# Mixture-of-experts kernel on one core: one read for both row numbers of a unit, down sums in 128 columns, units in five lists, results fetched into dead buffers

## The chip, the cores and the metric

One core of a Trainium2 chip runs the kernel. The metric is device time in microseconds (us), the median of the runs shown. Engines are named as in the profile: PE (TensorE) for matmuls, PEld its weight loads, DVE (VectorE), ACT (ScalarE), POOL (GpSimd), SP (SyncE, which here only reads registers and issues DMAs). A "q" behind an engine's name means its sequencer.

## The reference

Two residual layers on x of 8 batches x 1024 tokens x 128 values. The first is a small graph layer that touches only the first 25 tokens of each batch. The second is a mixture of eight experts, and nearly all the time goes there:

```python
logits = xt @ Wr + br                       # 8192 tokens, 8 experts
top_p, top_idx = top_k(softmax(logits), 2)
weights = top_p / top_p.sum(-1)
xn = (xt - mu) * rsqrt(var + eps)
xe = xn * ln_g[e] + ln_b[e]
h  = gelu(xe @ W1[e] + b1[e])               # 128 -> 512
y  = h @ W2[e] + b2[e]                      # 512 -> 128
out = x + sum over the two chosen experts of weight * y
```

## The kernel before, in words

Each token goes through its two chosen experts only. The kernel sorts the 16384 (token, expert) pairs into one region of rows per expert in DRAM (`pool`), works through the regions in units of 256 rows, scatters each result row to its token's place in DRAM (`picked`), and at the end adds the two results of each token.

**Routing.** The tokens come in eight tiles of 1024. For each tile PE, ACT and DVE work out logits, the two experts and the row numbers, and POOL sends the rows to `pool` with indirect DMAs (L515), 16 for a tile. After the last tile DVE works out a table of units (L1030 to L1054): 71 units, for each the first row in `pool` and the offsets of its expert's weights and biases. PE turns the table onto one partition and DVE copies it to `unit_t`. Units made only of rows of the first seven tiles come first (49 of them), so that the work can start before the last tile's rows have landed; the rest follow. Those are two lists of eight experts each.

**Unit loop.** All engines run the same loop, six units in a pass (`unit_loop`, L330); the first two passes and the last are written out, the others are loops on registers. Unit u goes through:

- SP (`load`, L430): reads the unit's row number from `unit_t` into a register (L431), waits until the buffer is free, issues the transposing DMA of 256 rows to `bT` (L439), then reads the row number of unit u-3 in the same way (`load_ids`, L446) and issues the DMA of that unit's token numbers to `kept` (L451). `sp.value_load` with bounds also checks the value in the sequencer. Units 4 to 11 also issue a padding DMA each (`pad`, L426 and L427). There are six buffers of each kind.
- PE (`up`, L1287): for each of four chunks of the hidden layer three matmuls of 256 columns (the weights and the rows are each split into two f16 parts). Then `down` of unit u-2 (L1300): for each chunk and each half of 128 rows, a wide matmul of 256 columns (both parts of W2 against the high part of h, L1314) and a narrow one of 128 (high part of W2, low part of h, L1319). The wide one leaves two sums of 128 columns side by side in PSUM.
- ACT (`gelus`): four gelus (L680), then the high f16 part of half of h (L688).
- DVE (`units`, L1109): first sum and bias of unit u-3 (`output_first`, L1098), the high part of the other half of h (`first_parts`, L1070), the second sum of unit u-3 (`output_second`, L1105), the low parts (`second_parts`, L1079).
- POOL (`store`, L558): two indirect DMAs that scatter 128 result rows each (L565).

Each engine runs its list in order; the links are semaphores. `up` of unit u waits for `split_done` of unit u-3 and for its rows.

**Ending.** After the loop SP waits until all units are stored (`all_stored`), then fetches the results of the eight tiles (`fetch`, L464), 1 MB each in two halves, into four buffers that lie over the unit buffers. ACT scales the second result of each token (L703), DVE adds the scaled first (L1138) and the second (L1143), half a tile at a time, and SP writes each half out (L473) and then fetches a half of the tile four further on.

Of the kernel before, what the change touches and what calls it, by code (L numbers as in the profile page):

```python
# [19 lines left out]
ALU = mybir.AluOpType  # L20
# [43 lines left out]
def build(nc, x, adj, gW1, gb1, gW2, gb2, fusion, Wr, br, ln_g, ln_b, W1, b1, W2, b2,  # L64
# [14 lines left out]
    CAP = N + UNIT  # L79

# [3 lines left out]
    V = 2 * E  # L84
# [7 lines left out]
    NS = S // P  # L92
    LAST = NS - 1
# [10 lines left out]
    with ExitStack() as ctx:  # L104
# [69 lines left out]
        runs_i = sb("runs_i", [P, 2, E], I32)  # L174
        runs = sb("runs", [P, 2, E])
        upto = sb("upto", [P, 1 + V])
        before = sb("before", [P, V])
# [6 lines left out]
        unit_row, unit_w, unit_b, unit_d = (unit_t[:, i, 0:NU] for i in range(4))  # L184
# [132 lines left out]
        y_in = [sem(f"y_in{k}") for k in range(YB)]  # L317
# [47 lines left out]

        def all_stored(eng):
            for k in range(UNROLL):
                eng.wait_ge(stored[k], 16 * HALVES * (PASSES + (k < REST)))

        @block.sync  # L370
        def _(sp):
# [89 lines left out]
            half = [slice(h * B // 2, (h + 1) * B // 2) for h in range(2)]  # L461

            def fetch(g, h):
                sp.dma_start(yb[:, g % YB, half[h], :], picked_tiles[tile_of(g)][:, half[h], :]  # L464
                             ).then_inc(y_in[g % YB] if h else x_in[g], 16)
# [115 lines left out]
        def _(act):  # L581
# [112 lines left out]
            for g in range(NS):  # L694
                for h in range(2):
                    if h:
                        act.wait_ge(y_in[g % YB], 16 * (g // YB + 1))
                    else:
                        act.wait_ge(x_in[g], 32)
                    for b in range(h * B // 2, (h + 1) * B // 2):  # L700
                        n = g * B + b
                        y = yb[:, g % YB, b, D:2 * D]
# [4 lines left out]
        def _(ve):  # L707
# [43 lines left out]
            ve.wait_ge(ranks_consts, 5)  # L751
            ve.memset(e_step[:, :], 1.0)
            ve.memset(upto[:, 0:1], 0.0)
            ve.memset(before[:, 0:E], 0.0)
# [4 lines left out]
            ve.memset(e_step[:, E - 1:E], -float(E - 1))  # L759
# [271 lines left out]
            after(ve.tensor_tensor(runs_i[:, :, :], base[:, HEAD:NS + 1:NS - HEAD, :], less[:, :, :], ALU.subtract))  # L1031
            after(ve.tensor_scalar(runs_i[:, :, :], runs_i[:, :, :], UNIT.bit_length() - 1, None, ALU.logical_shift_right))
            after(ve.tensor_copy(runs[:, :, :], runs_i[:, :, :]))
            after(ve.tensor_tensor_scan(upto[:, 1:1 + E], ones[:, 0:E], runs[:, 0, :], 0.0, ALU.mult, ALU.add))
            after(ve.tensor_scalar(upto[:, 1:1 + E], upto[:, 1:1 + E], float(EARLY), None, ALU.min))
            after(ve.tensor_tensor(before[:, E:V], upto[:, 1:1 + E], upto[:, 0:E], ALU.subtract))
            after(ve.tensor_tensor(runs[:, 1, :], runs[:, 1, :], before[:, E:V], ALU.subtract))
            after(ve.tensor_tensor_scan(upto[:, 1 + E:1 + V], ones[:, 0:E], runs[:, 1, :], float(EARLY), ALU.mult, ALU.add))
            after(ve.tensor_tensor(shift[:, :], before[:, :], upto[:, 0:V], ALU.subtract))
# [328 lines left out]
```

## Time and profile before

| what | value |
|---|---|
| device time, three runs | 478.76, 480.02, 480.81 us (median 480.02) |
| profiled execution | 479.14 us, of which the trace's span is 477.4 us |
| PE / PEld busy | 307.7 / 249.1 us |
| DVE busy | 343.6 us |
| ACT busy | 293.8 us |
| POOL busy | 272.8 us |
| DMA | 51.16 MB, mean 107 GB/s |
| first fetch of results (L464) issued | 439.54 us |
| a half tile's fetch, issue to landing, median of 16 | 6.5 us |
| granted TensorE clock, mean | 0.848 |

Busy times are sums over stages that have different limits: routing to about 184 us, the unit loop from there to about 440 us, the ending after it. SP has no busy time in the profile, since all that it does counts as sequencer work; it is seen in the chain of waits and in the timeline of its DMA issues. In the chain, "issue" is time in which nothing shown held the engine up, as between two instructions of a sequencer. A matmul's shown duration is longer than its share of the engine, since matmuls are pipelined: the distance from start to start tells what one costs.

### The profile page before, as it was taken

Reading aid. Unit: us, or ns where it says so; the run is one execution under the profiler, and the core shown is the slowest. Engines: PE = TensorE matmul, PEld = TensorE weight load, DVE = VectorE, ACT = ScalarE, POOL = GpSimd, SP = SyncE. Lnnn points to the kernel's source line nnn. Section 1 sums busy time; section 2 is a strip of 40 time slices with the busy share of each in tenths; the row PEclk is TensorE's granted clock in tenths of the full one; section 3 lists DMA queues with packets and bytes.
Section 4 is the critical chain, followed back from the end, with each engine's and each line's share of the span. In section 5 each row is a group of like instructions: output and inputs, shape, how many; then the busy total and the mean of one; then the engine's idle time right before and its main releaser. Section 6 shows DMA issues by size and latency. Waiting matters only on the chain.

```text
span 477.4 us, 10115 instructions
## 1 busy us (share of the span) xinstructions
PE 307.7 (64%) x2442; PEld 249.1 (52%) x2443; DVE 343.6 (72%) x818; ACT 293.8 (62%) x607; POOL 272.8 (57%) x302
## 2 busy tenths in 40 slices
PE   1355259995790512867799888988888888891000
PEld 0344156974760401745688676766767667671000
DVE  6666687260685981756869888889888888892895
ACT  2477457279104711954868877877878787780763
POOL 2034777777777777675447656556555565665000
PEclk9999999666755555988989999999999999997555
DMA  6896111111111114454333333333333333331999
GB/s 173 238 304 202 52 56 48 54 50 56 48 53 58 46 50 128 92 106 100 80 73 93 78 83 73 82 88 72 83 80 76 67 77 64 68 72 23 353 372 318
DMA packets 101953, 51.16 MB, mean 107 GB/s; under 512 B 64332, under 2 KB 96538, under 8 KB 101926
## 3 DMA queue, kind: packets, MB, share of 16 engines
q1 hardware_dynamic: 93286, 33.99, 28.8%
q0 software_dynamic: 8640, 16.87, 11.2%
q8 instruction: 10, 0.16, 0.1%
q14 instruction: 17, 0.14, 0.1%
HBM read 19.18 MB, written 23.14 MB: 89 GB/s over the span
## 4 chain that ended last, share of the span: by engine, by line
SPq 42%; POOL 24%; issue 17%; DVE 7%; DMA 6%; PE 1%; ACT 1%; POOLq 0%; DVEq 0%; ACTq 0%
POOL pool L515 23%; SPq L439 19%; SPq L431 7%; SPq L446 7%; SPq L451 7%; DMA shared<-picked 2%; DVE res L1138 2%; DMA pool<-rows,pos 2%; DVE res L1143 1%; DVE stats L854 1%; DMA res<-in_x_dram 1%; SPq L426 1%; SPq L427 1%; PE bank L1202 1%; DMA shared<-pool 1%
## 5 line engine op out<-in xcount | busy, mean ns | idle before, releaser
L565 POOL DMA_INDIRECT picked<-shared,kept x142 | 139.7, 984 | 94.2 <-DVE shared L1105 50.8
L680 ACT ACTIVATE hidden<-hidden,b1T,scl 128x256 f32<-128x256 f32 x284 | 135.3, 537 | 57.2 <-PE hidden L1296 56.9
L515 POOL DMA_INDIRECT pool<-rows,pos x128 | 128.9, 1007 | 64.3 <-issue 37.2
L1296 PE MATMUL hidden<-shared,w1p 128*128 128x256 f16 x852 | 113.0, 281 | 43.2 <-DMA shared<-pool 38.8
L1296 PEld LDWEIGHTS hidden<-shared,w1p 128*128 x852 | 77.8, 100 | 73.3 <-issue 62.6
L1314 PE MATMUL bank<-w2p,shared 128*128 x568 | 107.8, 276 | 2.4 <-DVE shared L1079 2.4
L1319 PE MATMUL bank<-w2p,shared 128*128 x568 | 91.9, 222 | 0.0
L1079 DVE SCALAR_TENSOR_TENSOR shared<-hidden,scl,shared 128x1024 f16<-128x1024 f32 x71 | 90.6, 1275 | 0.3
L1070 DVE TENSOR_SCALAR shared<-hidden,scl 128x512 f16<-128x512 f32 x71 | 53.2, 750 | 18.6 <-ACT hidden L680 12.0
L1314 PEld LDWEIGHTS bank<-w2p,shared 128*128 128x128 f16 x568 | 56.4, 99 | 9.3 <-issue 3.0
L1202 PE MATMUL bank<-ident,xt 128*128 128x128 f32 x64 | 22.8, 460 | 57.8 <-ACT xt L607 57.8
L1098 DVE SCALAR_TENSOR_TENSOR shared<-bank,scl,xtT 128x256 f32<-128x256 f32 x71 | 34.2, 482 | 35.4 <-PE bank L1314 33.3
L1319 PEld LDWEIGHTS bank<-w2p,shared 128*128 128x128 f16 x568 | 56.4, 99 | 2.1
L688 ACT ACTIVATE shared<-hidden,scl 128x512 f16<-128x512 f32 x71 | 48.8, 687 | 6.7
L1202 PEld LDWEIGHTS bank<-ident,xt 128*128 128x128 f32 x64 | 12.0, 193 | 67.3 <-issue 60.2
L703 ACT ACTIVATE shared<-shared,gate 128x128 f32<-128x128 f32 x64 | 20.4, 390 | 22.4 <-DMA shared<-picked 22.3
L1105 DVE SCALAR_TENSOR_TENSOR shared<-bank,scl,shared 128x256 f32<-128x256 f32 x71 | 33.7, 475 | 0.1
L1211 PE MATMUL hidden<-wr_sb,xtT 128*128 128x8 f32 x128 | 29.6, 362 | 2.2 <-ACT xtT L616 2.0
L1211 PEld LDWEIGHTS hidden<-wr_sb,xtT 128*128 128x128 f32 x128 | 28.4, 328 | 3.4 <-ACT xtT L616 2.3
L908 DVE TENSOR_TENSOR base<-hidden,base 128x8 f32<-128x8 f32 x8 | 1.3, 166 | 37.6 <-PE hidden L1222 37.5
L602 ACT ACTIVATE norm<-norm 128x16 f32<-128x16 f32 x8 | 1.7, 216 | 39.4 <-DVE norm L866 39.4
L607 ACT ACTIVATE xt<-res,norm 128x128 f32<-128x128 f32 x60 | 23.9, 480 | 1.9 <-DVE norm L874 1.9
(191 smaller groups left out, 326.2 us busy)
## 6 DMA issues: line engine op xcount, KB each, us to landing
shared<-picked SPq DMA_DIRECT2D x16, 512.0 KB, 6.5
res<-in_x_dram SPq DMA_DIRECT2D x8, 512.0 KB, 5.8
out_dram<-res SPq DMA_DIRECT2D x16, 256.0 KB, 6.0
picked<-shared,kept POOLq DMA_INDIRECT x142
w1f<-in_L_ffn_W_dram SPq DMA_DIRECT2D x1, 2048.0 KB, 11.6
w2f<-in_L_ffn_W_dram SPq DMA_DIRECT2D x4, 512.0 KB, 10.8
pool<-rows,pos POOLq DMA_INDIRECT x128, 2.3
shared<-in_L_gnn_W_dram SPq DMA_DIRECT2D x2, 640.0 KB
```

The lines of the kernel that those rows point to most:

```text
L439: sp.dma_start_transpose(bT[:, k], pool[bass.ds(row, UNIT), 0:D].bitcast(F16)).then_inc(bT_in[k], 16)
L515: po.indirect_dma_start(pool, bass.IndirectOffsetOnAxis(ap=pos[:, g, b, which:which + 1], axis=0), rows[:, g, b, :], None).then_inc(landed ...
L565: po.indirect_dma_start(picked, bass.IndirectOffsetOnAxis(ap=kept[:, n, a:a + 1], axis=0), ob[:, n, a, :], None, bounds_check=2 * N - 1, o ...
L680: ins = act.activation(hidden[k % 3][:, c * UNIT:(c + 1) * UNIT], hidden[k % 3][:, c * UNIT:(c + 1) * UNIT], ACT.Gelu, bias=b1T[:, bass.ds ...
L688: act.activation(hp[:, k % 3, 0, 0:HSPLIT], hidden[k % 3][:, 0:HSPLIT], ACT.Copy, scale=scl[:, 1:2]).then_inc(hi_done[k], 1)
L1070: ve.tensor_scalar(hp[:, n % 3, 0, HSPLIT:], hidden[n % 3][:, HSPLIT:], scl[:, 1:2], None, ALU.mult).then_inc(halfway[n], 1)
L1079: ve.scalar_tensor_tensor(hp[:, n % 3, 1, :], hidden[n % 3][:, :], scl[:, 1:2], hp[:, n % 3, 0, :], ALU.mult, ALU.subtract).then_inc(split ...
L1202: mm = pe.transpose(bank[4 + h][:, (b % 4) * P:(b % 4 + 1) * P], xt[:, g % 2, b, :], ident[:, :])
L1211: mm = pe.matmul(bank[6][:, b * E:(b + 1) * E], xtT[:, b * P:(b + 1) * P], wr_sb[:, :], start=True, stop=True)
L1296: mm = pe.matmul(o, w1p[:, bass.ds(w + (2 * c + wa) * P, P)], bT[:, k, xa, :], start=(m == 0), stop=(m == 2))
L1314: return pe.matmul(o[:, a * UNIT:(a + 1) * UNIT], hp[:, n % 3, 0, s], w2p[:, bass.ds(w + 2 * c * P, 2 * P)], start=(c == 0 and a == 0), st ...
L1319: return pe.matmul(o[:, a * UNIT:a * UNIT + P], hp[:, n % 3, 1, s], w2p[:, bass.ds(w + 2 * c * P, P)], start=False, stop=False)
```

## The change

- **One read.** DVE writes a second table `unit_rows`, with the row numbers of units u and u-3 beside each other. SP reads both with one instruction (`both_rows`), and the new call names a reason to leave out the check of the value.
- **Down sums.** `down` now has three matmuls of 128 columns for each chunk and half, all into the same 128 columns of PSUM. So one DVE instruction (`output`) in place of two takes the result out, and `second_parts` directly follows `first_parts`.
- **Five lists.** The table's lists are now: units done after seven tiles that hold rows of the first six; other units done after seven tiles (49 in these two); the remaining ones with rows of the first six tiles; with rows of the first seven; the rest. After 57 units (`MOST`) the results of tiles 0 to 5 are complete, after 63 (`ALL_BUT_ONE`) those of tile 6. (Tiles are counted in the kernel's order; six here are the tiles g = 0 to 5.)
- **Fetches.** Each tile's results get a place of their own, in buffers that are dead by then (`w1f`, `w2f`, `rows`). SP fetches tiles 0 to 6 as the stored units allow, between the last units' token numbers, and tile 7 after the last unit. ACT and DVE still start on them only after their last unit.

```diff
+    LISTS = 5
+    V = LISTS * E
+    MOST = EARLY + E
+    ALL_BUT_ONE = (2 * LAST * (S // (S // P)) * B + E * (UNIT - 1)) // UNIT
+        unit_rows = sb("unit_rows", [1, P, 4], I32)
-        YB = 4
-        take = carver(SHARED)
-        yb = take(YB * B * 2 * D).rearrange("p (k b w) -> p k b w", k=YB, b=B)
+        free = [w1f[:, :], w2f[:, :], rows[:, :, :, :].rearrange("p n b w -> p (n b w)")]
+        Y = B * 2 * D
+        yb = [free[min(g // 2, 2)][:, (g % 2 + 2 * (g // 6)) * Y:(g % 2 + 2 * (g // 6) + 1) * Y].rearrange("p (b w) -> p b w", b=B)
+              for g in range(NS)]
...
+            def both_rows(u):
+                _, pair = nc.values_load_multi_w_load_instructions(
+                    unit_rows[0:1, bass.ds(u, 1), 0:2].rearrange("o u r -> o (u r)"), engines=[mybir.EngineType.SP], min_val=0,
+                    max_val=E * CAP, skip_runtime_bounds_check_because=TABLE_MIN)
+                return pair
             def load(u, k, done):
-                row = sp.value_load(unit_row[0:1, bass.ds(u, 1)], min_val=0, max_val=E * CAP)
+                row, row_back = both_rows(u)
...
-                    load_ids(u - IDS_LAG, k, IDS_LAG, done)
-            def load_ids(u, k, lag, done):
+                    load_ids(row_back, k, IDS_LAG, done)
+            def load_ids(row, k, lag, done):
                 n = slot(k, lag)
-                row = sp.value_load(unit_row[0:1, bass.ds(u, 1)], min_val=0, max_val=E * CAP)
...
+            def fetch(g):
+                for h in range(2):
+                    sp.dma_start(yb[g][:, half[h], :], picked_tiles[tile_of(g)][:, half[h], :]
+                                 ).then_inc(last_in if h and g == LAST else x_in[g], 16)
+            def stored_below(n):
+                for k in range(UNROLL):
+                    sp.wait_ge(stored[k], 16 * HALVES * len(range(k, n, UNROLL)))
+            stored_below(MOST)
+            fetch(0)
+            fetch(1)
             for lag in range(IDS_LAG, 0, -1):
-                load_ids(NU - lag, REST, lag, at_end)
-            all_stored(sp)
-            for g in range(YB):
-                for h in range(2):
-                    fetch(g, h)
+                load_ids(both_rows(NU + IDS_LAG - lag)[1], REST, lag, at_end)
+                fetch(2 + IDS_LAG - lag)
+            fetch(2 + IDS_LAG)
+            stored_below(ALL_BUT_ONE)
+            fetch(LAST - 1)
+            stored_below(NU)
+            fetch(LAST)
             for g in range(NS):
                 for h in range(2):
                     sp.wait_ge(summed, 2 * g + h + 1)
                     sp.dma_start(out_tiles[tile_of(g)][:, half[h], :], res[:, g, half[h], :]).then_inc(out_sent, 16)
-                    if g + YB < NS:
-                        fetch(g + YB, h)
...
+            ve.tensor_copy(done_by[:, 5, :], runs[:, 3, :])
+            after(ve.tensor_tensor(counts[:, 0:E], runs[:, 0, :], runs[:, 1, :], ALU.min))
+            after(ve.tensor_tensor_scan(firsts[:, 1:1 + E], ones[:, 0:E], counts[:, 0:E], 0.0, ALU.mult, ALU.add))
...
+            after(ve.tensor_tensor(done_by[:, 3:5, :], runs[:, 1:3, :], done_by[:, 2:3, :].to_broadcast([P, 2, E]), ALU.max))
+            after(ve.tensor_tensor(counts[:, :], flat[:, E:V + E], flat[:, 0:V], ALU.subtract))
+            after(ve.tensor_tensor_scan(upto[:, 1:1 + V], ones[:, 0:V], counts[:, :], 0.0, ALU.mult, ALU.add))
...
+            ve.tensor_copy(unit_rows[0:1, 0:NU, 0], bank[7][0:1, 0:NU])
+            ve.tensor_copy(unit_rows[0:1, IDS_LAG:NU + IDS_LAG, 1], bank[7][0:1, 0:NU])
             tell(ve.tensor_copy(unit_t[0:1, :, :], bank[7][0:1, :].rearrange("p (i u) -> p i u", i=4)), table_ready)
...
-                ve.wait_ge(halfway[n], done(k, lag, 2, 1))
+                ve.wait_ge(halfway[n], done(k, lag))
...
-                ve.scalar_tensor_tensor(to, first, scl[:, 4:5], bias, ALU.mult, ALU.add).then_inc(halfway[n], 1)
-            def output_second(k, lag, done):
-                n = slot(k, lag)
-                ve.wait_ge(halfway[n], done(k, lag, 2))
-                _, second, to = output(n)
-                ve.scalar_tensor_tensor(to, second, scl[:, 4:5], to, ALU.mult, ALU.add).then_inc(evacuated[n], 1)
+                sums = bank[4 + n % 2][:, 0:UNIT].rearrange("p (a d) -> p a d", a=HALVES)
+                ve.scalar_tensor_tensor(ob[:, n, :, :], sums, scl[:, 4:5], bias, ALU.mult, ALU.add).then_inc(evacuated[n], 1)
...
-                        if c == 0:
-                            wide()
-                            narrow()
-                        else:
-                            narrow()
-                            mm = wide()
+                        to = o[:, a * P:(a + 1) * P]
+                        pe.matmul(to, hp[:, n % 3, 1, s], w2p[:, bass.ds(w + 2 * c * P, P)],
+                                  start=(c == 0 and a == 0), stop=False)
+                        for part in range(2):
+                            mm = pe.matmul(to, hp[:, n % 3, 0, s], w2p[:, bass.ds(w + (2 * c + part) * P, P)], start=False,
+                                           stop=(part == 1 and c == HC - 1 and a == HALVES - 1))
```

## Rows read from the trace of the kernel before

**Rows 1.** Page, chain that ended last: share of the span by engine.
```profile
SPq 42%; POOL 24%; issue 17%; DVE 7%; DMA 6%; PE 1%; ACT 1%; POOLq 0%; DVEq 0%; ACTq 0%
```

**Rows 2.** Chain of waits at unit 0: start us, us, what.
```profile
184.45 0.03 SPq L418
```

**Rows 3.** Chain of waits, one unit on SP: same columns.
```profile
303.34 1.22 SPq L439
...
304.60 0.27 SPq L446
...
305.16 0.05 SPq L451
...
306.12 0.16 SPq L431
...
306.39 0.05 SPq L439
...
306.48 1.24 SPq L439
```

**Rows 4.** Waits of the whole span: us in total, times, longest us.
```profile
PE hidden L1296 <- DMA shared<-pool: 38.8, 46, 8.9
```

**Rows 5.** Timeline of PE, starts of `up` of units 12, 14, 19, 70.
```profile
233.87 0.39 PE L1296 MATMUL hidden<-shared,w1p 128*128 128x256 f16 x2
...
243.66 1.48 PE L1296 MATMUL hidden<-shared,w1p 128*128 128x256 f16 x12
...
257.34 0.94 PE L1296 MATMUL hidden<-shared,w1p 128*128 128x256 f16 x7
...
425.19 0.28 PE L1296 MATMUL hidden<-shared,w1p 128*128 128x256 f16 x1 [0.29 <-DMA shared<-pool]
```

**Rows 6.** Timeline of SP's DMA issues, one unit with a padding DMA.
```profile
210.10 1.24 SPq L439 DMA_TRANSPOSE shared<-pool  x1
...
214.36 1.23 SPq L439 DMA_TRANSPOSE shared<-pool  x1
```

**Rows 7.** Ending: us, PE, PEld, DVE, ACT, POOL busy, PEclk, DMA share, GB/s.
```profile
440.00:477.40 37.40, 0.00 (x0) 0.00 (x0) 28.22 (x80) 20.43 (x64) 0.00 (x0) 0.50 1.05 337
```

**Rows 8.** Source lines L431 (SP), L1284 (PE): ns min/median/max, first and last start.
```profile
L431 SPq SEQ_ASSERT  x71: 18/18/37, 181.2 to 422.2; - x71
...
L1284 PEldq TENSOR_LOAD <-unit_t x93: 297/303/554, 180.1 to 423.3; - x93
```

**Rows 9.** Timeline of PE inside one `down`: narrow twice, wide, narrow, wide.
```profile
304.92 0.27 PE L1319 MATMUL bank<-w2p,shared 128*128 x2
305.03 0.27 PE L1314 MATMUL bank<-w2p,shared 128*128 x1
...
305.20 0.27 PE L1314 MATMUL bank<-w2p,shared 128*128 x1
```

**Rows 10.** Page, group of the narrow matmuls' weight loads.
```profile
L1319 PEld LDWEIGHTS bank<-w2p,shared 128*128 128x128 f16 x568 | 56.4, 99 | 2.1
```

**Rows 11.** Timeline of PEld in the routing: eight loads.
```profile
172.37 0.40 PEld L1222 LDWEIGHTS hidden<-onehot,ones 128*128 128x128 bf16 x8
```

**Rows 12.** Timeline of DVE, the second sum of one unit.
```profile
250.59 0.48 DVE L1105 SCALAR_TENSOR_TENSOR shared<-bank,scl,shared 128x256 f32<-128x256 f32 x1
```

**Rows 13.** Timeline of DVE while the table is made.
```profile
176.08 0.17 DVE L1038 TENSOR_TENSOR_SCAN upto<-ones,runs 128x8 f32<-128x8 f32 x1
176.29 0.18 DVE L1039 TENSOR_TENSOR shift<-before,upto 128x16 f32<-128x16 f32 x1
```

**Rows 14.** Timeline of DVE in the ending; first the last unit's first sum.
```profile
432.96 0.48 DVE L1098 SCALAR_TENSOR_TENSOR shared<-bank,scl,xtT 128x256 f32<-128x256 f32 x1 [0.90 <-PE bank L1314]
...
452.31 1.13 DVE L1138 SCALAR_TENSOR_TENSOR res<-shared,gate,res 128x128 f32<-128x128 f32 x4
...
454.08 1.13 DVE L1138 SCALAR_TENSOR_TENSOR res<-shared,gate,res 128x128 f32<-128x128 f32 x4
...
472.42 0.69 DVE L1143 TENSOR_TENSOR res<-res,shared 128x512 f32<-128x512 f32 x1 [0.24 <-ACT shared L703]
```

More of the change, by code:

```diff
@@ L173, in build @@
         ct_i = sb("ct_i", [1, E], I32)
-        runs_i = sb("runs_i", [P, 2, E], I32)
-        runs = sb("runs", [P, 2, E])
+        runs_i = sb("runs_i", [P, 4, E], I32)
+        runs = sb("runs", [P, 4, E])
+        firsts = sb("firsts", [P, 1 + 2 * E])
+        done_by = sb("done_by", [P, LISTS + 1, E])
+        counts = sb("counts", [P, V])
         upto = sb("upto", [P, 1 + V])
-        before = sb("before", [P, V])
         origin = sb("origin", [P, V + 1])
@@ L183, in build @@
         unit_t = sb("unit_t", [1, 4, P], I32)
-        unit_row, unit_w, unit_b, unit_d = (unit_t[:, i, 0:NU] for i in range(4))
+        unit_w, unit_b, unit_d = (unit_t[:, i, 0:NU] for i in range(1, 4))
+        unit_rows = sb("unit_rows", [1, P, 4], I32)
         gx = sb("gx", [P, HALF, D])
@@ L316, in build @@
         stored = [sem(f"stored{k}") for k in range(NB)]
-        y_in = [sem(f"y_in{k}") for k in range(YB)]
+        last_in = sem("last_in")
         scaled = sem("scaled")
@@ L455, in _ @@
             unit_loop(sp, load, mid=EARLY_PASSES, between=all_sent)
-            for lag in range(IDS_LAG, 0, -1):
-                load_ids(NU - lag, REST, lag, at_end)
-            all_stored(sp)
[L461 to L465, printed above, removed]
-            for g in range(YB):
-                for h in range(2):
-                    fetch(g, h)
+            half = [slice(h * B // 2, (h + 1) * B // 2) for h in range(2)]
+            def fetch(g):
[8 more added lines that the diff above has]
+            fetch(1)
+            for lag in range(IDS_LAG, 0, -1):
+                load_ids(both_rows(NU + IDS_LAG - lag)[1], REST, lag, at_end)
[5 more added lines that the diff above has]
+            fetch(LAST)
             for g in range(NS):
@@ L751, in _ @@
             ve.wait_ge(ranks_consts, 5)
+            ve.memset(unit_rows[0:1, :, :], 0)
             ve.memset(e_step[:, :], 1.0)
             ve.memset(upto[:, 0:1], 0.0)
[L754 removed]
+            ve.memset(firsts[:, 0:1], 0.0)
+            ve.memset(done_by[:, 0, :], 0.0)
             ve.memset(origin[:, V:V + 1], float(2 ** 20))
@@ L1033, in _ @@
             after(ve.tensor_copy(runs[:, :, :], runs_i[:, :, :]))
[L1034 to L1038, printed above, removed]
@@ L1039, in _ @@
-            after(ve.tensor_tensor(shift[:, :], before[:, :], upto[:, 0:V], ALU.subtract))
-            for i in range(2):
-                ins = ve.scalar_tensor_tensor(origin[:, i * E:(i + 1) * E], shift[:, i * E:(i + 1) * E], float(UNIT),
-                                              e_start[:, :], ALU.mult, ALU.add)
-            after(ins)
+            ve.tensor_copy(done_by[:, 5, :], runs[:, 3, :])
+            after(ve.tensor_tensor(counts[:, 0:E], runs[:, 0, :], runs[:, 1, :], ALU.min))
@@ new lines, in _ @@
+            after(ve.tensor_tensor_scan(firsts[:, 1:1 + E], ones[:, 0:E], counts[:, 0:E], 0.0, ALU.mult, ALU.add))
+            after(ve.tensor_scalar(firsts[:, 1:1 + E], firsts[:, 1:1 + E], float(EARLY), None, ALU.min))
+            after(ve.tensor_tensor(done_by[:, 1, :], firsts[:, 1:1 + E], firsts[:, 0:E], ALU.subtract))
+            after(ve.tensor_tensor(counts[:, 0:E], runs[:, 0, :], done_by[:, 1, :], ALU.subtract))
+            after(ve.tensor_tensor_scan(counts[:, E:2 * E], ones[:, 0:E], counts[:, 0:E], 0.0, ALU.mult, ALU.add))
@@ L1110, in units @@
                 if done(k, 3) is not None:
-                    output_first(u, k, 3, done)
+                    output(u, k, 3, done)
                 if done(k, 1) is not None:
                     first_parts(k, 1, done)
-                if done(k, 3) is not None:
-                    output_second(k, 3, done)
                 if done(k, 1) is not None:
@@ L1311, in down @@
                         s = slice(c * UNIT + a * P, c * UNIT + (a + 1) * P)
-                        def wide():
-                            return pe.matmul(o[:, a * UNIT:(a + 1) * UNIT], hp[:, n % 3, 0, s],
-                                             w2p[:, bass.ds(w + 2 * c * P, 2 * P)], start=(c == 0 and a == 0),
-                                             stop=(c == HC - 1 and a == HALVES - 1))
-                        def narrow():
-                            return pe.matmul(o[:, a * UNIT:a * UNIT + P], hp[:, n % 3, 1, s],
-                                             w2p[:, bass.ds(w + 2 * c * P, P)], start=False, stop=False)
-                        if c == 0:
-                            wide()
-                            narrow()
-                        else:
-                            narrow()
-                            mm = wide()
+                        to = o[:, a * P:(a + 1) * P]
[4 more added lines that the diff above has]
+                                           stop=(part == 1 and c == HC - 1 and a == HALVES - 1))
                 mm.then_inc(down_done[n], 1)
```

48 lines of the change are left out of this document (26 added, 22 removed).

## The prediction

> **What bounds the kernel now.** Read the chain of waits first: SP's sequencer holds 42% of the span and pure issue time another 17%, while PE, ACT and DVE together hold under a tenth [rows 1]. POOL's 24% belongs to the routing, which ends at 184.45 [rows 2]; the change leaves POOL alone there. So the question is what SP does in the unit loop. Following the chain through one unit [rows 3], SP issues the transpose of unit u at 303.34 (1.22 us of sequencer time), reads the row number of unit u-3 from 304.60, issues the token numbers from 305.16, reads and checks its next row number, and issues the next transpose at 306.48. Nothing in it is a wait: SP works 3.14 us for this unit without a gap.
>
> Then look at who waits for SP: PE waited for the transposed rows 46 times [rows 4]. The starts of `up` give the pace [rows 5]: from unit 12 (233.87) to unit 70 (425.19) 191.3 us, 3.30 a unit. The same rows hold the second bound. From unit 14 (243.66) to unit 19 (257.34) PE was catching up and shows no wait for rows at either end, and five units took 13.68, 2.74 each. PE, ACT, DVE and POOL all had to do their part of those units, so none of them needs much more than 2.74. SP is slower than the rest by 0.56 a unit.
>
> Two more stretches count. In units 4 to 11 a padding DMA is added and SP takes 4.26 [rows 6]. In the ending, from 440 to the end, the DMA engines are full (share 1.05, 337 GB/s) while DVE works 28.2 of 37.4 us [rows 7]: the 8.4 MB of results and 4.2 MB of output bound it.
>
> **The change part by part.**
>
> *One read.* The whole read of L446 goes, 304.60 to 305.16, 0.56 us, and with it one check. The check of L431 goes too, from 306.12 to 306.39, 0.27, if the new call emits none. I expect that: PE's read, written with the same reason, shows its load and no SEQ_ASSERT, where SP's line has one per unit [rows 8]. That is 0.83 a unit. Unknown is what the second word costs: nothing, or another load of 0.30 [rows 8]. I take nothing, as one instruction carries both. SP then needs 3.30 - 0.83 = 2.47 a unit (2.77 with the second load), so it stops being the bound, and SP runs ahead until its buffers are full. What is late next is the group of engines at 2.74.
>
> *Down sums on PE.* Columns are unchanged: 8 x (256 + 128) before, 24 x 128 after. Two narrow matmuls in a row start 0.11 apart in sum (304.92 to 305.03), and a wide with a narrow takes 0.17 (305.03 to 305.20), so 128 columns cost 0.055 [rows 9]. 24 x 0.055 = 1.32, as before. The unknown is whether a stream of nothing but small ones, each with its own weight load, holds that pitch: the rows show two in a row, not 24. Lower bound 0.055; upper bound 0.099, the duration of one load [rows 10], if loads stop overlapping. I take 0.055, because eight loads of 128 columns in the routing took 0.40 in all, 0.05 each [rows 11], so loads overlap. The Trainium skill, page "TensorE: Matmul & The Clock Gate", section "Back-to-back issue gap", speaks against it: it gives about 81 ns a matmul for a sustained stream of load and matmul pairs at 128 columns. By that the unit would be 24 x 0.026 = 0.62 longer and the whole 464; the two narrow ones at 0.055 disagree, but they are only two.
>
> *One output instruction on DVE.* L1105, 0.48 a unit [rows 12], goes. DVE was in step with the others in units 14 to 19 with it, so this opens slack on DVE and moves nothing by itself while PE's 1.32 + 1.32 for `up` and `down` and ACT's gelus stay: the pace is between 2.64 (PE's columns alone) and 2.95 (jitter between engines that now all lie close). I take the measured 2.74. `second_parts` now waits for the write of `first_parts` with nothing between; queued behind it is only the next unit's `output`, and the freed 0.48 covers the wait.
>
> *The first units.* Units 1 to 3 lose a check each (0.27), units 4 to 12 a read and a check (0.83): 0.8 + 7.5 = 8.3 us earlier at unit 12, all of it on SP's path.
>
> *The table.* Between the last ranks and the table stand 17 dependent DVE operations where there were 10, at 0.21 each (176.08 to 176.29) [rows 13]: 1.5, with two more copies and longer lists about 2.0. SP had checked unit 0's row at 181.2 [rows 8] and then waited for the sent rows until 184.45 [rows 2]. So 3.2 us of slack hide it; beyond that it would cost its excess, once. The larger memsets at the start lie ahead of DVE's first wait for x. The order of the lists changes neither the number of units nor what one costs.
>
> *The ending.* Before, from PE's start of unit 70 to the end: 477.4 - 425.19 = 52.2. After: the last result is out with the first sum, 432.96 + 0.48 = 433.44 [rows 14], 8.25 behind that start. Then DVE adds 16 halves; where it isn't held up, one takes 1.77 (452.31 to 454.08): 28.3. The last half's write stays as it was, from the end of the last sum (472.42 + 0.69) to 477.4: 4.3. Together 40.8, so 11.4 less. It needs the fetches out of the way: a tile is 1.05 MB, 3.1 at 337 GB/s. Tile g is wanted at 8.25 + 3.5 g. SP's last row check, just ahead of unit 70's transpose, comes at 422.2 even now [rows 8], 3 before that `up`; a first fetch from there, with the page's 6.5 to landing, puts tile g at about 3.5 + 3.1 (g + 1), in time for each. Tile 7 waits for the last store, 439.5 - 425.2 = 14 in (the first fetch before), plus 6.5, and is wanted at 33. The new waits of SP for stored units stand ahead of the token numbers of units 68 to 70, for which POOL waits: but a unit is stored 14 us, some five units, after its `up`, so when unit 70's transpose is out units up to about 64 are stored, and the waits for 57 and 63 are met. Those token numbers also stand behind up to five tiles in SP's queue, up to 15.5 us; the last store has 12 us to spare before it delays tile 7, and SP runs ahead by then, so I cost both at nothing. With the DMA wait gone, DVE becomes the bound of the ending. Nothing of ACT's is late: its 20.4 us [rows 7] are fewer than DVE's.
>
> *Sum*, against the profiled execution's 479.14: - 8.3 (first units) - 58 x 0.56 = 32.5 (loop) - 11.4 (ending) = 426.9. The median of the runs is 0.9 above that execution, so 428.
>
> **The rivals.**
>
> *The checks stay.* If both values are checked, only one load goes: 0.56 - 0.27 = 0.29 a unit. SP stays the bound at 3.01: 479.14 - 9 x 0.29 - 58 x 0.29 - 11.4 + 0.9 = 449. Against it: PE's line. 8 in 100.
>
> *PE is paced by instructions, not columns.* 16 matmuls now take 1.32, 0.083 each; at that pace 24 take 1.98 and a unit 3.40. Then the loop gains nothing (58 x 0.10 = 5.8 lost) and the first units and the ending remain: 479.14 - 8.3 + 5.8 - 11.4 + 0.9 = 466. For it: no long run of small matmuls stands in the trace. Against it: the pair at 0.11. 7 in 100. The Trainium skill's figure of 81 ns, from the section named above, would put it here as well.
>
> *Slower: each weight load stands in front of its matmul.* In `down`, at 0.099 for each of 24 [rows 10], a unit grows by 24 x 0.044 = 1.06 to 3.80, and 58 x 0.50 = 29.0 is lost: 479.14 - 8.3 + 29.0 - 11.4 + 0.9 = 488. It decides from where it eats the other gains, 19.7 / 58 = 0.34 a unit over 3.30, that is from 0.093 a matmul. For it: narrow ones have stood beside wide ones so far, under which a load can hide. Against it: the eight loads in 0.40. 6 in 100.
>
> *The read saves nothing* (two loads and two checks under one name): only the ending gains, 479.14 - 11.4 + 0.9 = 469. 4 in 100.
>
> **How the numbers follow.** 70 in 100 for the forecast; its own range is 422 to 444 (2.64 to 2.95 a unit, and at the upper end a third off the ending's gain). 5 in 100 are left for what I don't see. The range that holds 8 in 10 reaches over the rival with checks and leaves a few us on the near side, 419 to 456. Faster by over 0.5% (about what a measurement of this kernel can tell from no change): 92 in 100, all cases but the slower one and part of the unseen; within 0.5% 2; slower 6.
>
> **What would show it.** SP's chain: no L446 read, no SEQ_ASSERT on its row reads, and SP waiting for `up_done` or for stored units in the loop; PE's starts from unit 12 to 70 at about 2.74; the matmuls of `down` 0.055 apart; DVE's L1098 successor alone per unit; unit 0's transpose still released at about 184.5 by the sent rows; DVE adding its 16 halves without a gap over 0.2 from the last unit on, and the DMA share of the ending well under 1. It would be wrong if PE's starts are still 3.3 apart, or if DVE waits for fetched tiles at the end.

## The result, and the profile after

The changed kernel takes 437.05 us (median of 434.87 to 440.43, four runs), the kernel before beside it 480.41: a ratio of 0.911, interval 0.904 to 0.918. The forecast was 428; the range holds the time, and 9 us of the expected gain are missing. The profiled execution took 435.82 with a span of 434.1, so everything below is against 435.82 and 479.14.

Where it went is read in three stretches, by the starts of `up` in TensorE's timeline. All kernels of this section stand in one table, since the stretches tell the experiments apart as well. The lead is the time from the issue of unit 70's transpose to its `up`, the ending the time from that `up` to the end of the span.

| kernel | median us | up(0) | up(12) | up(70) | us a unit, 12 to 70 | lead | ending |
|---|---|---|---|---|---|---|---|
| before | 480.4 | 188.1 | 233.9 | 425.2 | 3.30 | 2.9 | 52.2 |
| the change | 437.05 | 190.5 | 230.7 | 394.8 | 2.83 | 10.8 | 39.3 |
| two checked reads | 478.0 | 188.0 | 234.9 | 434.6 | 3.44 | 4.4 | 41.8 |
| two plain reads | 442.2 | 188.6 | 229.5 | 397.1 | 2.89 | 3.3 | 43.6 |
| wide down products | 430.7 | 189.2 | 227.3 | 385.9 | 2.73 | 4.8 | 41.9 |
| fetches last | 449.1 | 190.5 | 228.9 | 393.4 | 2.84 | 10.8 | 53.2 |
| TensorE in a straight line | 439.0 | 189.5 | 230.5 | 397.6 | 2.88 | 4.0 | 41.4 |
| the same, old reads | 436.95 | 188.9 | 227.9 | 393.9 | 2.86 | 5.1 | 41.3 |
| pads early | 430.9 | 191.9 | 224.8 | 389.2 | 2.84 | 10.7 | 39.3 |
| straight line, pads early | 432.2 | 192.4 | 225.1 | 390.4 | 2.85 | 5.1 | 40.2 |
| offsets carried | 430.6 | 190.1 | 229.3 | 387.1 | 2.72 | 5.0 | 41.3 |
| wide, pads, one word a unit | 420.4 | 191.4 | 223.6 | 377.3 | 2.65 | 8.5 | 40.1 |
| carried, pads, one word a unit | 421.1 | 191.5 | 224.0 | 379.3 | 2.68 | 10.5 | 39.3 |

Terms of the sum, forecast and found: up to unit 12, 8.3 and 3.2; the loop 58 x 0.56 = 32.5 and 27.2 (0.47 a unit); the ending 11.4 and 12.9. 479.14 - 3.2 - 27.2 - 12.9 = 435.8. The first two terms fell short by 5.1 and 5.3; the ending gave 1.5 more than forecast and hides part of that.

The chain of the changed kernel by engine, from its page, answers [rows 1]:

```profile
PE 42%; POOL 26%; issue 12%; DVE 8%; SPq 5%; DMA 4%; ACT 2%; ACTq 0%; DVEq 0%; POOLq 0%
```

Its waits of PE for the transposed rows (us in total, times, longest) answer [rows 4]:

```profile
PE hidden L1314 <- DMA shared<-pool: 10.4, 2, 7.2
```

SP's sequencer fell from 42% to 5% and PE took its place. Where PE waited 46 times for rows, two waits are left, both in the first units. In the loop PE is the bound; SP's lead over it grows from 5.7 us at unit 12 to 10.8 at unit 70.

Inside one pass of six units, the timeline of PE in the changed kernel (against [rows 5]): first three plain units of one pass, then the turn of the loop in a later one (units 30 to 32).

```profile
236.99 1.47 PE L1314 MATMUL hidden<-shared,w1p 128*128 128x256 f16 x12
239.64 1.47 PE L1314 MATMUL hidden<-shared,w1p 128*128 128x256 f16 x12
242.29 1.47 PE L1314 MATMUL hidden<-shared,w1p 128*128 128x256 f16 x12
...
281.63 0.83 PE L1314 MATMUL hidden<-shared,w1p 128*128 128x256 f16 x6
282.64 0.83 PE L1314 MATMUL hidden<-shared,w1p 128*128 128x256 f16 x6 [0.19 <-issue]
...
283.86 0.28 PE L1335 MATMUL bank<-w2p,shared 128*128 x2
284.12 0.23 PE L1332 MATMUL bank<-w2p,shared 128*128 x1
...
284.82 1.74 PE L1314 MATMUL hidden<-shared,w1p 128*128 128x256 f16 x12
...
286.96 0.27 PE L1335 MATMUL bank<-w2p,shared 128*128 x2
287.21 0.23 PE L1332 MATMUL bank<-w2p,shared 128*128 x1
...
287.94 0.27 PE L1314 MATMUL hidden<-shared,w1p 128*128 128x256 f16 x1
```

A plain unit takes 2.65: PE's columns alone, nothing between. At the turn a unit starts at 281.63, the next at 284.82 (3.19) and 287.94 (3.12). The idle time lies in the middle of each `up` (the `issue` mark, and 1.74 for 12 products where a plain unit shows 1.47), and between 283.86 and 284.12 and between 286.96 and 287.21 in the middle of each `down`. These are four of the five places at which the sequencer reads a weight offset in these two units. About 1.05 us a pass is lost at the turn, 0.18 a unit: the distance from 2.65 to 2.83.

The first units: SP's DMA issues in the timeline (against [rows 6]),

```profile
210.65 0.37 SPq L431 DMA_DIRECT2D pool<-fill  x1
211.16 1.24 SPq L450 DMA_TRANSPOSE shared<-pool  x1
...
214.86 1.26 SPq L450 DMA_TRANSPOSE shared<-pool  x1
```

the `up` of units 7, 8 and 9 in PE's timeline,

```profile
210.86 1.80 PE L1314 MATMUL hidden<-shared,w1p 128*128 128x256 f16 x12
...
217.30 2.74 PE L1314 MATMUL hidden<-shared,w1p 128*128 128x256 f16 x12 [3.17 <-DMA shared<-pool]
...
222.39 1.83 PE L1314 MATMUL hidden<-shared,w1p 128*128 128x256 f16 x12
```

and the same stretch by busy times (columns as in [rows 7]):

```profile
207.00:214.00 7.00, 6.54 (x79) 4.98 (x76) 5.64 (x7) 5.56 (x12) 5.25 (x6) 1.00 0.55 125
214.00:226.00 12.00, 8.82 (x81) 7.62 (x79) 5.19 (x7) 5.63 (x12) 8.07 (x9) 0.72 0.52 111
```

With a pad in it a unit of SP takes 3.70 (211.16 to 214.86), where PE needs 2.65. By unit 8 PE has used up SP's lead: the unit's transpose is issued at 211.16, its rows are awaited until 217.30, and PE stands idle for 3.17. The granted clock of the stretch is 0.72: unit 8 runs at the lower of the clock's two levels, 1.2 GHz (its `up` takes 2.74, where a plain one takes 1.47), and the next `up` starts 5.09 later.

The ending, in the same columns (against [rows 7]):

```profile
397.00:434.06 37.06, 3.57 (x59) 3.11 (x56) 32.05 (x86) 21.15 (x68) 7.98 (x8) 0.64 0.89 270
```

DVE's timeline in it, the last unit's sum, the first two halves and the last instruction (against [rows 14]):

```profile
402.42 0.48 DVE L1124 SCALAR_TENSOR_TENSOR shared<-bank,scl,xtT 128x256 f32<-128x256 f32 x1 [1.44 <-PE bank L1335]
402.82 1.13 DVE L1156 SCALAR_TENSOR_TENSOR res<-w1f,gate,res 128x128 f32<-128x128 f32 x4
...
404.60 1.13 DVE L1156 SCALAR_TENSOR_TENSOR res<-w1f,gate,res 128x128 f32<-128x128 f32 x4
...
430.64 0.69 DVE L1161 TENSOR_TENSOR res<-res,rows 128x512 f32<-128x512 f32 x1
```

The only wait for a fetched result after up(70), from the waits of that stretch:

```profile
ACT rows L722 <- DMA rows<-picked: 0.7, 3, 0.3
```

DVE goes from the last unit's sum into the first result with no gap and adds 16 halves 1.78 apart, 402.8 to 431.3. The fetches stay ahead of it. VectorE is the bound there, as forecast.

### The profile page after: what moved, and what is told of

Same layout as the page of the kernel before. It is cut to its first block, busy times and chain, and to the rows that moved or that the text cites. A ratio compares the mean times of both kernels' runs of the same rounds, so it can differ in the third digit from the quotient of the medians.

```text
span 434.1 us, 11094 instructions
## 1 busy us (share of the span) xinstructions
PE 304.6 (70%) x3010; PEld 261.0 (60%) x3011; DVE 321.6 (74%) x759; ACT 291.4 (67%) x607; POOL 276.1 (64%) x302
## 4 chain that ended last, share of the span: by engine, by line
PE 42%; POOL 26%; issue 12%; DVE 8%; SPq 5%; DMA 4%; ACT 2%; ACTq 0%; DVEq 0%; POOLq 0%
POOL pool L532 26%; PE hidden L1314 20%; PE bank L1335 13%; PE bank L1332 7%; DVE res L1156 4%; SPq L450 2%; DMA pool<-rows,pos 2%; DMA shared<-pool 1%; DVE stats L875 1%; SPq L436 1%; DMA res<-in_x_dram 1%; PE bank L1220 1%; SPq L461 1%; ACT hidden L697 1%; SPq L430 1%
## 5 line engine op out<-in xcount | busy, mean ns | idle before, releaser
L532 POOL DMA_INDIRECT pool<-rows,pos x128 | 132.0, 1031 | 64.2 <-issue 37.2
L1314 PE MATMUL hidden<-shared,w1p 128*128 128x256 f16 x852 | 112.3, 280 | 13.4 <-DMA shared<-pool 10.4
L1335 PE MATMUL bank<-w2p,shared 128*128 x1136 | 106.8, 220 | 0.0
L1332 PE MATMUL bank<-w2p,shared 128*128 x568 | 101.7, 221 | 2.3 <-DVE shared L1110 2.2
L1314 PEld LDWEIGHTS hidden<-shared,w1p 128*128 x852 | 79.8, 100 | 31.3 <-issue 20.7
L1335 PEld LDWEIGHTS bank<-w2p,shared 128*128 128x128 f16 x1136 | 88.6, 99 | 1.2
L1101 DVE TENSOR_SCALAR shared<-hidden,scl 128x512 f16<-128x512 f32 x71 | 53.2, 750 | 14.8 <-ACT hidden L697 9.6
L1332 PEld LDWEIGHTS bank<-w2p,shared 128*128 128x128 f16 x568 | 55.9, 98 | 7.1 <-issue 5.3
L929 DVE TENSOR_TENSOR base<-hidden,base 128x8 f32<-128x8 f32 x8 | 1.3, 167 | 40.1 <-PE hidden L1240 40.1
L660 ACT ACTIVATE w1p<-w1f,scl 128x4096 f16<-128x4096 f32 x1 | 3.7, 3707 | 28.7 <-DVE scl L967 28.7
L875 DVE BATCH_NORM_STATS2 stats<-res 128x6 f32<-128x128 f32 x64 | 16.4, 283 | 1.7 <-DMA res<-in_x_dram 1.7
## 6 DMA issues: line engine op xcount, KB each, us to landing
w1f<-in_L_ffn_W_dram SPq DMA_DIRECT2D x1, 2048.0 KB, 10.8
```

The lines of the kernel that those rows point to most:

```text
L532: po.indirect_dma_start(pool, bass.IndirectOffsetOnAxis(ap=pos[:, g, b, which:which + 1], axis=0), rows[:, g, b, :], None).then_inc(landed ...
L1101: ve.tensor_scalar(hp[:, n % 3, 0, HSPLIT:], hidden[n % 3][:, HSPLIT:], scl[:, 1:2], None, ALU.mult).then_inc(halfway[n], 1)
L1314: mm = pe.matmul(o, w1p[:, bass.ds(w + (2 * c + wa) * P, P)], bT[:, k, xa, :], start=(m == 0), stop=(m == 2))
L1332: pe.matmul(to, hp[:, n % 3, 1, s], w2p[:, bass.ds(w + 2 * c * P, P)], start=(c == 0 and a == 0), stop=False)
L1335: mm = pe.matmul(to, hp[:, n % 3, 0, s], w2p[:, bass.ds(w + (2 * c + part) * P, P)], start=False, stop=(part == 1 and c == HC - 1 and a == ...
```

## The experiments

**Which part took SP out of the way.** Two kernels change the read alone.

```
-    _, pair = values_load_multi(unit_rows[u, 0:2], unchecked)
+    pair = value_load(unit_rows[u, 0]), value_load(unit_rows[u, 1])      # checked
```

> The changed kernel with the two row numbers of a unit read one by one and each read kept its bounds check, as in the kernel before; five lists, 128-column down products and early fetches stay. Theory A (the loop was bound by SyncE, and the read and its checks are what took it off): SyncE needs 3.2 to 3.3 us a unit again where PE needs 2.83, so unit 12 to unit 70 takes 58 x 3.25 = 188 us instead of 164, the units with a pad 4.2 instead of 3.7 each (8 x 0.5 = +4): about 437 + 24 + 4 = 465 us. Rival B (TensorE's cheaper down products and VectorE's single output brought the gain of the loop, the reads were hidden): under 443 us.

Measured 478.0, ratio 0.996 [0.992, 1.000]: A's direction, but 13 us above its number. With this one edit next to nothing is left of the change: the ending still gains 10.4, and the loop loses 8.3. A unit is 3.44, not 3.25, and not the 3.30 of the kernel before. The rows of the read line show a part that had not been counted:

```profile
L436 SPq FUSED_REGOPS  x247: 46/152/187, 183.3 to 442.9; - x124
L436 SPq TENSOR_LOAD <-unit_rows x148: 261/283/483, 182.8 to 442.6; - x148
L436 SPq SEQ_ASSERT  x148: 18/18/37, 183.5 to 443.1; - x148
```

Beside the check's register operation (0.15) and assert most reads in the loop have an address operation of their own, 0.05 and its gap of 0.04 (247 register operations for 148 checks). In the kernel before, the second read of a unit had one in half of the loop's 54 units:

```profile
L446 SPq FUSED_REGOPS  x98: 46/152/160, 193.1 to 427.4; - x98
```

That makes some 0.04 a unit; where the rest of the 0.14 over the kernel before comes from is open.

```
+    pair = values_load(unit_rows[u, 0], unchecked), values_load(unit_rows[u, 1], unchecked)
```

> The changed kernel with two separate one-word reads without a check in the place of the one two-word read. Theory A (a read of two words takes 0.48 to 0.58 us where one word takes 0.27 to 0.30, so the second word costs as much as a second read, and all that was saved is the two checks): SyncE stays at 2.65 to 2.75 us a unit, time 437 us within 2 us. Rival B (the joint read saves a read's fixed time of about 0.27 us and the slack of SyncE against TensorE's 2.83 is only 0.13): SyncE 2.95 a unit, 58 x 0.12 = +7 us and +2 in the units with pads: 446 us.

Measured 442.2, ratio 0.920 [0.912, 0.927]: between A and B. SP needs 2.89 a unit, and so does the loop. A read of one word takes 0.28, the joint read of two 0.49, as the rows of both kernels show (two plain reads first, then the change):

```profile
L436 SPq TENSOR_LOAD <-unit_rows x142: 262/278/487, 182.8 to 405.9; - x142
```

```profile
L436 SPq TENSOR_LOAD <-unit_rows x74: 476/492/699, 184.8 to 397.6; - x74
```

The second word costs 0.21, a second read 0.28 plus its address operation. So dropping the two checks brought some 36 us (478.0 to 442.2), and the joint read some 5 (442.2 to 437.05). The second is small for its noise: the intervals of the two ratios overlap, and the traces have 3.6 of it in the loop.

**What the 128-column products do.**

```
-    matmul(to, lo, w[128]); matmul(to, hi, w[128]); matmul(to, hi, w_low[128])
+    wide (256 columns, hi) and narrow (128 columns, lo) in turn; two output instructions
```

> The changed kernel with the down products of the kernel before (256 and 128 columns in turn, four addresses a unit in place of eight) and VectorE's two output instructions a unit. Theory A (once SyncE is out of the way VectorE would be the bound: 2.78 us busy a unit in the kernel before and four gaps between instructions, about 2.95 to 3.05): 58 x 0.17 = +10 us: about 447 us. Rival B (TensorE's sequencer is what holds the loop at 2.83, four addresses fewer at 0.11 to 0.12 us shorten the turn of the loop by about 0.5 us in two units of six, and VectorE keeps up): 58 x (2.83 - 2.70) = -8 us: 430 us. Rival C (neither): 437.

Measured 430.7, ratio 0.898 [0.892, 0.905]: rival B's number. This part of the change costs about 6 us. The two forms need the same time of PE's array, 2.63 and 2.65 a plain unit, but the narrow form needs eight addresses where the wide one needs four, in register operations of `down` that follow each other 0.11 to 0.13 apart. They eat the lead of PE's sequencer, and at the turn, where reads stand in front of products, that lead is short: with the wide products the first two units of a pass take 2.6 to 3.0 from unit 24 on, where the change takes 2.9 to 3.3. VectorE's second instruction did not matter at 2.73 a unit.

**The turn of TensorE's loop.** Three kernels. First, all 71 units written out, each offset read once in the `down` before.

> The changed kernel with TensorE's 71 units written out in a straight line (no loop, constant waits) and each unit's weight offset read once, in the down products of the unit before; the other engines keep their loops. Theory A (the 1.05 us that each pass of six loses is TensorE's own sequencer at the turn of its loop: the branch, the counter and three to five reads that have no lead): the periods of 3.2 and 3.1 us fall to 2.65, and SyncE with 2.70 us a unit becomes the bound: 58 x (2.83 - 2.70) = -7.5 us: about 429.5 us. Rival B (the loss at the turn comes from the loops of SyncE, ScalarE or VectorE, which stay): within 1.5 us of 437. Rival C (a straight line of some 5,000 instructions has to be fetched, and the fetch costs more than the turn): slower than 437.

Measured 439.0, ratio 0.914 [0.910, 0.917]: no gain, and by the time alone rival C. But the periods of 3.2 and 3.1 are gone; stalls of up to 1.7 us at irregular places stand in their stead, where PE waits for transposes (12 times, 9.5 us in all). SP was level with PE, and single issues of SP had become longer. SP's transposes (ns min/median/max), first of this kernel, then of the change:

```profile
L459 SPq DMA_TRANSPOSE shared<-pool x71: 1186/1216/2605, 185.2 to 393.6; - x71
```

```profile
L450 SPq DMA_TRANSPOSE shared<-pool x71: 1186/1210/1756, 185.7 to 384.0; - x71
```

The packets of code from 232 to 382 us (packets, MB, share), in the same order:

```profile
q8 instruction: 18, 0.29, 0.9%
```

```profile
q8 instruction: 2, 0.03, 0.1%
```

The two go together in time: from 195 us on, each of this kernel's 14 issues of over 1.4 us overlaps such a packet, and in the thirteen traces 48 of 49 such issues do, against 59 of the 817 shorter ones. The kernel before has one too, of 2.44 us. What joins a packet of code to a slow issue on SP, no run shows. The run with the reads left where they were:

> TensorE in a straight line as in the run with each offset read once, but with the reads where the changed kernel has them: at the first unit of six the offset of the unit itself just ahead of its products and that of two units back inside them, at the second unit one more. Theory A1 (of the 1.05 us a pass most is the reads without lead: each 0.3 for the read and 0.16 for its address): the turn still costs about 0.6 us a pass, 58 units take 58 x 2.75: about 432.5 us. Rival A2 (most is the branch and the loop's counter): as the run with each offset read once, within 1 us.

Measured 436.95, ratio 0.912 [0.908, 0.915]. A1's number fell, as PE waited for rows here too (7 times, 3.7 us from unit 12 to 70). Its time says nothing of the turn, its periods do. Without any branch the first two units of six, from 279.28 and 282.43, still take 3.15 and 2.96:

```profile
276.51 1.47 PE L1323 MATMUL hidden<-shared,w1p 128*128 128x256 f16 x12
279.28 1.75 PE L1323 MATMUL hidden<-shared,w1p 128*128 128x256 f16 x12
282.43 1.65 PE L1323 MATMUL hidden<-shared,w1p 128*128 128x256 f16 x12
285.39 1.47 PE L1323 MATMUL hidden<-shared,w1p 128*128 128x256 f16 x12
```

So most of the loss is the reads and not the branch. The third keeps the loop and moves only the reads:

```
+    over_turn = three registers
     k == 0:  held[0], held[-1], held[-2] come from over_turn, not from memory
+    last unit of a pass: read the next pass's offset into over_turn in its down products
```

> The changed kernel with TensorE's loop kept, but the weight offset of the next pass's first unit is read in the down products of the last unit of a pass, and it and the offsets of the last two units go over the turn in three registers; the three to four reads without lead at the turn are gone, the code does not grow, every product and address stays. Theory A (most of the 1.05 us a pass is those reads): the periods of 3.2 and 3.1 us fall to 2.65 to 2.8, SyncE with 2.70 a unit becomes the bound and its lead over TensorE stays at 3 to 5 us: 58 x (2.83 - 2.71) = -7 us: 430 us. Rival B (the eight addresses of the 128-column products, 0.11 to 0.12 us each, keep TensorE's sequencer late whatever is read): within 2 us of 437. Rival C (the branch): the loss of 0.3 us a pass stays, 2.70, not told apart from A by the time, only by the first period of a pass.

Measured 430.6, ratio 0.900 [0.896, 0.904], theory A's number: the first unit of a pass takes 2.75, the last 2.65 to 2.75, the rest 2.65, with every 128-column product in place. The pass shown is one of those in which both take 2.75:

```profile
306.34 1.47 PE L1314 MATMUL hidden<-shared,w1p 128*128 128x256 f16 x12
308.99 1.47 PE L1314 MATMUL hidden<-shared,w1p 128*128 128x256 f16 x12
311.74 1.48 PE L1314 MATMUL hidden<-shared,w1p 128*128 128x256 f16 x12
314.49 1.47 PE L1314 MATMUL hidden<-shared,w1p 128*128 128x256 f16 x12
```

The 2.72 of the table is a mean that the first six units lift, at 3.04 each. From unit 30 to unit 66 PE and SP both take 2.67, and SP's lead stays between 3.5 and 4.0 us, where it grew in the change. Theory A's word that SP is the bound there isn't shown: in the last kernel of the table SP takes 2.54, and PE's units are no shorter, 2.68.

**The first units.**

```
-    pad(u - 4) ahead of the transposes of units 4 to 11
+    the eight pads as soon as the counts stand, in the wait for the table
```

> The changed kernel with the eight padding writes of SyncE moved from units 4 to 11 to the wait for the unit table (they need the counts, which stand some 7 us before the table); nothing else. Theory A (units 8 and 9 come late, by 3.2 us of waiting and 2.5 us at half clock behind it, because SyncE needs 3.7 us a unit while it pads, against 2.65 of TensorE): up(8) starts 2.65 to 2.9 us after up(7), up(12) at 225 instead of 230.7: about 432 us. Rival B (the 1.03 MB of padding then stand in the DMA queues ahead of the rows that unit 0 waits for and unit 0 comes 4 to 7 us later): 438 to 442 us.

Measured 430.9, ratio 0.900 [0.896, 0.903]: theory A. `up` of unit 12 starts at 224.75 though unit 0 comes 1.4 later than in the change, and after unit 0 no `up` waits for rows up to there; the stretch with the stall is now (columns as before)

```profile
207.00:226.00 19.00, 19.00 (x254) 17.37 (x253) 17.26 (x22) 18.15 (x36) 14.43 (x16) 1.00 0.50 98
```

PE without a gap at the full clock. With the straight line added:

> Both at once: TensorE in a straight line with each offset read once, and the padding writes in the wait for the table. If both theories hold the gains add, since they lie in different stretches: 437 - 7.5 - 5 = about 424.5 us. If SyncE is the bound behind both (2.70 us a unit from unit 0 on), up(70) comes at 190.5 + 70 x 2.70 = 379.5 and the end 39.3 later: 419 in the span, 420.6 in all. If padding delays unit 0: 430 us.

Measured 432.2, ratio 0.900 [0.896, 0.903], 8 us above the sum expected and near the 430 expected if the pads delay unit 0. Unit 0 does start 1.9 later than in the change, but unit 12 starts 5.6 earlier: the pads' gain is there, the straight line adds none, as by itself.

**The ending.**

```
-    fetches as soon as the units they need are stored, beside the last token numbers
+    all eight fetches after the last store, into the same buffers
```

> The changed kernel with all eight results fetched only when every unit is stored, all sixteen reads sent at once into the same dead buffers; five lists stay. Theory A (the ending is shorter by 12.9 us because the fetches run beside the last units): up(70) stays near 395, and from there to the end 50 to 52 us in place of 39.3: about 449 us. Rival B (the ending is shorter because eight buffers take all fetches at once and ScalarE and VectorE no longer wait for the refill of four): from up(70) to the end 42 to 45 us: about 441 us.

Measured 449.1, ratio 0.937 [0.930, 0.944]: theory A. Eight buffers without early fetches end in 53.2, no better than four; the two engines wait for fetched results again:

```profile
ACT w1f L716 <- DMA w1f<-picked: 16.1, 2, 14.2
DVE res L1150 <- DMA w1f<-picked: 10.9, 2, 10.4
```

The table adds what no run was made for. Among the kernels with early fetches the ending is 39.3 where SP leads by 10 us or more, 40.1 at a lead of 8.5, and 40.2 to 43.6 where it leads by 3 to 5. SP sends the fetches after its last transpose; that the lead is the cause is argued from this, as no run changes it alone.

**Bounds behind each other.** Two kernels take away all three, the pads, the turn and the second word: pads early, SP reading one word a unit (the row of three units back stays in a register, and the two copies that made the joint table go), and either the wide products or the carried offsets.

> The changed kernel with the down products and the two outputs of the kernel before (256 and 128 columns), the padding writes in the wait for the table, and SyncE reading one word a unit: the row of three units back stays in a register. Theory (the three bounds lie behind each other: padding in the first units, TensorE's turn, then SyncE at 2.70): SyncE falls to 2.4 to 2.5 a unit, TensorE at 2.63 to 2.70 is left: up(12) at 224.5, up(70) at 224.5 + 58 x 2.67 = 379.4, ending 41: about 422 us. Rival (VectorE with four instructions a unit, or the DMA queues, becomes the bound when SyncE goes faster): up(12) to up(70) stays at 158 us as in the run with the wide products: 425 us.

> The changed kernel with its 128-column products and one output, TensorE's offsets carried over the turn in registers, the padding writes in the wait for the table, and SyncE reading one word a unit. Theory: TensorE's array is the bound at 2.65 a unit: up(12) at 224.5, up(70) at 224.5 + 58 x 2.66 = 378.8, ending 39.3: 418 in the span, about 420 us. Rival (a fourth bound: GpSimd's two stores at 2.6 a unit, or ScalarE at 2.54 busy): loop 2.75 to 2.8, 425 us.

Measured 420.4, ratio 0.879 [0.875, 0.883], and 421.1, ratio 0.880 [0.876, 0.884]: both theories by their numbers, the rivals at 425 not. Both beat the change by 16 us or more. SP needs 2.54 a unit in both. What the one word a unit brings by itself was not run. In the first, PE is busy without a gap, and VectorE stands at the same mark:

```profile
300.00:360.00 60.00, 60.00 (x637) 53.96 (x635) 60.00 (x92) 57.28 (x115) 45.97 (x47) 1.00 0.47 104
```

## Why the prediction missed by 9 us

**SP was the bound, and what hid behind it.** It was right that SP set the pace, that the read emits no assert any more, and that taking SP off is most of the gain.

**The second word** was priced at nothing, with 0.30 as the other end. It costs 0.21. SP therefore needs about 2.70 a unit and not 2.47. In the loop of the change this hid behind PE; it shows in the first units.

**The loop: the term of 58 x 0.56.** The pace of 2.74 came from five units in which the others were catching up. From unit 14 to 19 they hold one of the turn's two long units, and wide products, and so show the array more than the turn. The down products were priced by columns and by weight loads alone. Their addresses were not counted, though the four of the kernel before stood in the trace: `down` now has eight, and PE's sequencer comes to the turn without lead, where three reads of 0.30 more than elsewhere stand in front of products. Measured 2.83; the term was 5.3 us too large. The runs with carried offsets and with wide products give 2.72 and 2.73, near the forecast's 2.74, but by chance: from unit 30 to 66 they take 2.67 and 2.69, and slower units ahead of that make up the mean.

**The rivals on PE.** The 24 products of a `down` follow each other 0.056 apart. Behind a plain `up`, whose 12 products take 12 x 0.109 = 1.31, they make up the 2.65 of a plain unit: 24 x 0.056 = 1.34. In PE's timeline of the changed kernel six of them fill the 0.33 from 284.32 to 284.65:

```profile
284.32 0.22 PE L1332 MATMUL bank<-w2p,shared 128*128 x1
284.37 0.28 PE L1335 MATMUL bank<-w2p,shared 128*128 x2
284.49 0.22 PE L1332 MATMUL bank<-w2p,shared 128*128 x1
284.54 0.28 PE L1335 MATMUL bank<-w2p,shared 128*128 x2
284.65 0.22 PE L1332 MATMUL bank<-w2p,shared 128*128 x1
```

So 0.055 was the right value, and the rivals that give an instruction or a weight load a time of its own fell. The figure of the Trainium skill ("TensorE: Matmul & The Clock Gate", section "Back-to-back issue gap") of about 81 ns at 128 columns does not hold for this stream; the measurement decides. The sum of the rival with loads in front of their products comes to 489 by its own terms, not 488.

**The first units: 8.3 forecast, 3.2 found.** Of the missing 5.1, 2.4 lie ahead of unit 0, whose `up` starts at 190.5 in place of 188.1; from unit 0 to unit 12 the change gained 5.5. Two things failed there. SP saved 0.56 in a unit with a pad (3.70 in place of 4.26), not 0.83; the second word makes 0.21 of the difference. And the step took SP's issue for PE's path: SP with pads is still slower than PE by a microsecond, and when PE has caught up, the rows of unit 8 take 6.1 us from issue to `up`; the stall of 3.17 and a unit at the lower clock follow. Moving the pads gives 6 us at unit 12.

**The table.** Forecast: 3.2 us of slack hide 2.0 of work. In the profiled execution the order of events held with nothing to spare: in the chain of the changed kernel the sent rows land at 185.46 and SP passes its wait at 185.50, with the read of the first row just done. This chain (start us, us, what) answers [rows 2]:

```profile
183.18 2.28 DMA pool<-rows,pos
...
185.50 0.03 SPq L422
```

In the seven other kernels with the same table the order was the other way: the chain reaches unit 0's transpose through the table and the read, and not through the sent rows. So it does in the run with wide products:

```profile
183.12 0.56 DVE unit_t L1085
...
184.11 0.68 SPq L436
...
184.83 0.03 SPq L422
```

The table's last copy ends at 180.0 in the kernel before and at 182.3 to 184.3 in these eight, 2.3 to 4.3 later, so the slack was used up and the sign named in the prediction, a release by the sent rows, failed in seven of eight. What it cost in time is open: these seven start `up` of unit 0 at 188.0 to 190.5, the kernel before at 188.1, and a kernel with two lists was not run.

**The ending: 11.4 forecast, 12.9 found.** The step held in each point: fetches beside the last units, VectorE as the bound, 16 halves at 1.78. It was mis-sized by 1.5 us: from the last sum (431.33) to the end (434.06) it takes 2.7, where 4.3 were carried over from the kernel before. The forecast also assumed that SP leads at the end, as it did in the change.

## What to carry to other kernels

When the engine that sets the pace is relieved, size the next bound from the units that carry its whole work, with its sequencer: addresses, register reads and the loop's turn count there as products do in the array. A read of a register needs lead: it belongs one unit ahead, over the turn too. And a gain on an issuing queue arrives only where the consumer has not already caught up with it.

## What the runs showed of the hardware

- Checking a register's value (0.27 each, a register operation of 0.15 and an assert) was worth some 36 us over 71 units with two reads.
- A two-word read takes 0.49 where one word takes 0.28; the words are not free.
- After 3.17 us without work PE's granted clock was at the lower of its two levels (1.2 in place of 2.4 GHz): `up` took 2.74 for its 12 products, against 1.47 in a plain unit.
- On the same columns, eight addresses in place of four cost 6 us, and three registers over a loop's turn win them back.
- Products of 128 columns, each with a weight load of its own, followed each other 0.056 apart, 24 in a row.
- TensorE in a straight line brought 18 packets of code in 150 us where the loop has 2, and issues of up to 2.6 us on SP. Of all issues of a transpose over 1.4 us, 48 of 49 overlap a packet of code. What links the two is open.
